# VectorE's operands for attention and routing in PSUM, a ring of three banks for g and u, and the layer norms on ScalarE

### Which function is being tuned?

```python
# x: 16 x 64 x 256, ctx: 16 x 64 x 256; 32 experts, inner width 96, 8 per token
x = x + wkv(w, u, layernorm(x), ctx)
x = x + moe(layernorm(x), gate_w, w_gate, w_up, w_down)
# wkv, along the 64 positions of each sequence and for each channel (without its scaling by a maximum):
#   y = (p + exp(u + k) * v) / (q + exp(u + k));  p, q = exp(w) * p + exp(k) * v, exp(w) * q + exp(k)
# moe: softmax, top 8 of 32, weights divided by their sum; an expert takes at most 512 tokens
#   y_e = (silu(h @ w_gate) * (h @ w_up)) @ w_down, added up with the weights
```

### What does the change do?

- The exponentials of the keys are written twice, to SBUF (`keys`) and in place over the transposed keys in PSUM. The products with the values, the numerators and the denominators are written in place in PSUM. A scan reads one operand in PSUM and writes to SBUF.
- A column of padding in front of each sequence goes; the first position's output is taken straight from the value.
- The routing weights take the logits' place in PSUM; the rest of the splitting of later tiles is in PSUM too.
- The layer norms are applied by ScalarE as x * rstd + offset; GpSimd computes the offset beside rstd.
- g and u share a ring of three banks, in the place of two for g and one for u. g of step n waits for t of step n - 2, u of step n for Silu of step n - 1.

```diff
-        y_ps, g_ps, u_ps, w_ps = bank[0:2], (bank[2], bank[6]), bank[3], bank[4]
+        y_ps, w_ps = bank[0:2], bank[4]
+        ring = (bank[2], bank[3], bank[6])
+        def g_ps(k):
+            return ring[2 * k % 3]
+        def u_ps(k):
+            return ring[(2 * k + 1) % 3]
...
-        ranks_ps = [bank[4][:, 0:(HT + 1) * E], bank[7][:, 288:288 + 2 * E]]
+        ranks_ps = [bank[7][:, 0:(HT + 1) * E], bank[7][:, 288:288 + 2 * E]]
...
+        def pairs(ps, n):
+            return ps[:, 0:n * PAIRS * S].rearrange("p (b s) -> p b s", s=S)
+        den_ps = [pairs(ps, n) for ps, n in zip(k_ps, (NT, NT, 1))]
+        num_ps = [pairs(ps, n) for ps, n in zip(v_ps, (NT, NT, 1))]
+        wts = [ps.rearrange("p (n e) -> p n e", e=E) for ps in logits_ps]
+        rest = [first_rest, bank[7][:, 448:448 + E].rearrange("p (n e) -> p n e", e=E)]
...
                 pool.wait_ge(var_ready, norm + 1)
-                pool.tensor_tensor(rstd[u.slot][:], var[u.slot][:], neg_half[:, 0:u.tiles], ALU.pow).then_inc(rstd_ready, 1)
+                if u.slot == 2 and u is not early:
+                    if norm is u.first_norm:
+                        pool.wait_ge(h_normed, u.n)
+                    else:
+                        pool.wait_ge(k_normed, u.n + 1)
+                chain.link(pool.tensor_tensor(rstd[u.slot][:], var[u.slot][:], neg_half[:, 0:u.tiles], ALU.pow))
+                pool.tensor_tensor(offset[u.slot][:], neg_mean[u.slot][:], rstd[u.slot][:], ALU.mult).then_inc(rstd_ready, 1)
...
             def exps(u):
                 act.wait_ge(k_turned if u.slot < 2 else v_turned, u.n + 1)
-                per, cols = u.tiles * BPT, u.tiles * P
-                for k in range(KT):
-                    fr = k_ps[u.slot][:, k * cols:(k + 1) * cols].rearrange("p (b s) -> p b s", s=S)
-                    last = nc.scalar.activation(keys[u.slot][:, k * per:(k + 1) * per, 1:], fr, ACT.Exp,
-                                                bias=shift[:, k:k + 1])
+                per = u.tiles * BPT
+                for to in (keys[u.slot], den_ps[u.slot]):
+                    for k in range(KT):
+                        rows = slice(k * per, (k + 1) * per)
+                        last = nc.scalar.activation(to[:, rows, :], den_ps[u.slot][:, rows, :], ACT.Exp, bias=shift[:, k:k + 1])
+                    if to is keys[u.slot]:
+                        last.then_inc(weights_ready, 1)
                 last.then_inc(keys_ready, 1)
+            def norm_apply(u, src, ready, norm):
+                act.wait_ge(rstd_ready, norm + 1)
+                for t in range(u.tiles):
+                    tile = u.tile + t
+                    last = nc.scalar.activation(normed[u.slot][:, t, :], src[:, bass.ds(tile, 1), :] if u.slot == 2 else src[:, tile, :],
+                                                ACT.Identity, bias=offset[u.slot][:, t:t + 1], scale=rstd[u.slot][:, t:t + 1])
+                last.then_inc(ready, 1)
+            def norm_x(u):
+                act.wait_ge(x_landed[u.slot], 32 if u.slot == 0 else 16)
+                norm_apply(u, x_sb, k_normed, u.first_norm)
+            def norm_h(u):
+                norm_apply(u, x1, h_normed, u.second_norm)
...
+                    if front and k == (1 if first_turn else 0):
+                        norm_x(front)
+                    if front and k == TURN_STEPS - 1:
+                        norm_h(front)
...
-            def project(n, half, part, slot, j, odd, group):
+            def project(n, half, part, slot, j, group):
                 tokens = slice(half * HALF, (half + 1) * HALF)
-                ps, ready = ((g_ps[odd], g_ready), (u_ps, u_ready))[part]
-                if part == 1:
-                    pe.wait_ge(t_ready, n + 1)
-                elif not isinstance(n, int) or n >= 2:
-                    pe.wait_ge(s_ready, n - 1)
+                ps, ready = ((g_ps(j), g_ready), (u_ps(j), u_ready))[part]
+                if part == 0 and (not isinstance(n, int) or n >= 2):
+                    pe.wait_ge(t_ready, n)
+                elif part == 1 and (not isinstance(n, int) or n >= 1):
+                    pe.wait_ge(s_ready, n)
...
-                by_decay = flat(factors[0 if s < 2 else 1][:])
+                by_decay = factors[0 if s < 2 else 1][:]
+                q, p = den_ps[s], num_ps[s]
+                dve.wait_ge(v_turned, u.n + 1)
+                link(nc.vector.tensor_scalar(by_row(mixed[s])[:, :, 0:1], p[:, :, 0:1], -1.0 if s < 2 else 1.0, None, ALU.mult))
+                dve.wait_ge(weights_ready, u.n + 1)
+                weighed = chain.add(nc.vector.tensor_tensor(p, keys[s][:], p, ALU.mult))
                 dve.wait_ge(keys_ready, u.n + 1)
-                dve.wait_ge(v_turned, u.n + 1)
-                v = v_ps[s][:, 0:KT * u.tiles * P].rearrange("p (b s) -> p b s", s=S)
-                nc.vector.tensor_scalar(values[s][:, :, 0:1], v[:, :, 0:1], SEED, None, ALU.mult)
-                weighed = chain.add(nc.vector.tensor_tensor(values[s][:, :, 1:], keys[s][:, :, 1:], v, ALU.mult))
                 dve.wait_ge(factors_ready, 2 * KT + 1)
-                q_done = chain.add(nc.vector.tensor_tensor_scan(flat(state[s][:, 1]), by_decay, flat(keys[s][:]), 0.0, ALU.mult, ALU.add))
+                q_done = chain.add(nc.vector.tensor_tensor_scan(flat(state[s][:, 1]), flat(by_decay), flat(q), 0.0, ALU.mult, ALU.add))
                 chain.wait(weighed)
-                p_done = chain.add(nc.vector.tensor_tensor_scan(flat(state[s][:, 0]), by_decay, flat(values[s][:]), 0.0, ALU.mult, ALU.add))
-                for to, now, before, done in ((den, keys, state[s][:, 1], q_done), (num, values, state[s][:, 0], p_done)):
+                p_done = chain.add(nc.vector.tensor_tensor_scan(flat(state[s][:, 0]), flat(by_decay), flat(p), 0.0, ALU.mult, ALU.add))
+                for now, before, done in ((q, state[s][:, 1], q_done), (p, state[s][:, 0], p_done)):
                     chain.wait(done)
                     for k in range(KT):
                         rows = slice(k * per, (k + 1) * per)
-                        last = nc.vector.scalar_tensor_tensor(out=to[s][:, rows, :], in0=now[s][:, rows, 1:], scalar=gain[:, k:k + 1],
-                                                              in1=before[:, rows, 0:S], op0=ALU.mult, op1=ALU.add)
-                    if to is den and s < 2:
+                        last = nc.vector.scalar_tensor_tensor(out=now[:, rows, 1:], in0=now[:, rows, 1:], scalar=gain[:, k:k + 1],
+                                                              in1=before[:, rows, 0:S - 1], op0=ALU.mult, op1=ALU.add)
+                    if done is q_done and s < 2:
                         last.then_inc(den_ready, 1)
                     else:
-                        done = chain.add(last)
-                return done
...
             def mix(u):
                 s = u.slot
+                inverse = inv[s][:]
                 if s < 2:
-                    y = keys[s][:, :, 1:]
                     dve.wait_ge(inv_ready, u.n + 1)
-                    link(nc.vector.tensor_tensor(y, den[s][:], inv[s][:], ALU.mult))
-                    link(nc.vector.scalar_tensor_tensor(out=den[s][:], in0=y, scalar=2.0, in1=inv[s][:],
+                    link(nc.vector.tensor_tensor(den_ps[s], den_ps[s], inverse, ALU.mult))
+                    link(nc.vector.scalar_tensor_tensor(out=inverse, in0=den_ps[s], scalar=2.0, in1=inverse,
                                                         op0=ALU.subtract, op1=ALU.mult))
-                nc.vector.tensor_tensor(mixed[s][:].rearrange("p (b s) -> p b s", s=S), num[s][:], den[s][:],
+                nc.vector.tensor_tensor(by_row(mixed[s])[:, :, 1:], num_ps[s][:, :, 1:], inverse[:, :, 1:],
                                         ALU.mult).then_inc(mixed_ready, 1)
...
             bonus_parts()
-            for u in first_units:
-                norm_x(u)
             stats_x(early)
             recur(first_units[0])
-            norm_x(early)
             recur(first_units[1])
             for u in first_units:
                 mix(u)
             add_mixed(*first_units)
             in_hand = recur(early)
-            for u in first_units:
-                norm_h(u)
             dve.wait_ge(gate_hi_ready, 1)
             nc.vector.tensor_tensor(gate_lo[:], gate_sb[:], gate_hi[:].bitcast(F32), ALU.subtract).then_inc(gate_ready, 1)
...
```

More of the change, by code:

```diff
@@ L18 @@
 LIMIT = 60.0
-SEED = 2.0 ** -56
 class Chain:
@@ L70, in program @@
     NT = 2
-    SP1 = S + 1
     CAP = 2 * (T * TOP // E)
@@ L112, in program @@
         gain = sb("gain", [P, KT])
-        factors = [sb(f"factors{i}", [P, n * BPT * KT, SP1]) for i, n in enumerate((NT, 1))]
+        factors = [sb(f"factors{i}", [P, n * BPT * KT, S]) for i, n in enumerate((NT, 1))]
         gate_sb = sb("gate_sb", [P, KT, E])
@@ L133, in program @@
         var, rstd = sets("var", lambda n: [P, n]), sets("rstd", lambda n: [P, n])
```

(111 more changed lines are left out.)

### What does the profiler show before the change?

The page is one execution under the profiler, slowest core; times in us unless marked ns, Lnnn a source line. Parts: engine busy times, 40 slices in busy tenths (PEclk is TensorE's granted clock), DMA queues, the critical chain, the costliest instruction groups (busy, mean ns, idle before and its releaser), DMA issues.

```text
span 299.5 us, 3887 instructions
## 1 busy us (share of the span) xinstructions
PE 255.4 (85%) x1077; PEld 194.1 (65%) x1077; DVE 169.9 (57%) x341; ACT 134.5 (45%) x211; POOL 168.3 (56%) x128
## 2 busy tenths in 40 slices
PE   5253889599399985999769997999999999999993
PEld 1222376487277764777548875787877878778772
DVE  5899956838965399544996438231533233223333
ACT  3442033293325833267334764254535635454421
POOL 5090100666445664466546776385878678786730
PEclk9956889989879995799979998899999999999999
DMA  6926000006005060140502314413250605430002
GB/s 200 291 76 158 0 2 0 0 1 165 14 0 158 0 175 2 27 131 0 158 0 64 94 46 114 102 57 87 73 146 12 160 12 146 101 126 0 0 2 71
DMA packets 39326, 22.23 MB, mean 74 GB/s; under 512 B 34192, under 2 KB 37264, under 8 KB 39312
## 3 DMA queue, kind: packets, MB, share of 16 engines
q1 hardware_dynamic: 38464, 21.63, 26.6%
q10 hardware_dynamic: 848, 0.43, 0.6%
HBM read 21.01 MB, written 1.05 MB: 74 GB/s over the span
## 4 chain that ended last, share of the span: by engine, by line
PE 58%; DVE 24%; issue 11%; DMA 2%; POOL 2%; ACT 1%; SPq 0%; DVEq 0%; POOLq 0%; ACTq 0%
PE bank L632 35%; PE bank L650 6%; PE bank L651 6%; PE bank L654 6%; DVE rest L943 2%; DMA x_sb<-in_x_dram 2%; DVE num L845 2%; DVE t_sb L977 2%; DVE den L845 2%; DVE state L840 2%; DVE den L856 2%; DVE state L838 1%; DVE t_sb L983 1%; DVE parts L939 1%; PE bank L639 1%
## 5 line engine op out<-in xcount | busy, mean ns | idle before, releaser
L323 POOL TENSOR_TENSOR wlo<-raw,whi 128x768 fp32r<-128x768 f32 x48 | 97.3, 2030 | 13.1 <-ACT whi L455 13.1
L348 POOL TENSOR_TENSOR t_lo<-t_sb,t_hi 128x512 fp32r<-128x512 f32 x47 | 61.0, 1297 | 72.6 <-ACT t_hi L481 72.6
L632 PE MATMUL bank<-h_hi,whi 128*128 128x512 f32 x192 | 82.9, 432 | 9.4 <-DVE t_sb L983 9.4
L977 DVE TENSOR_TENSOR t_sb<-bank,s_sb 128x512 f32<-128x512 f32 x48 | 33.2, 691 | 91.2 <-ACT s_sb L476 57.7
L481 ACT ACTIVATE t_hi<-t_sb 128x512 fp32r<-128x512 f32 x48 | 30.3, 631 | 111.1 <-DVE t_sb L983 111.1
L632 PE MATMUL bank<-h_lo,whi 128*128 128x512 f32 x192 | 79.0, 412 | 0.0
L632 PE MATMUL bank<-h_hi,wlo 128*128 128x512 f32 x192 | 78.9, 411 | 0.0
L455 ACT ACTIVATE whi<-raw 128x768 fp32r<-128x768 f32 x48 | 52.6, 1099 | 10.0 <-PE bank L654 6.7
L632 PEld LDWEIGHTS bank<-h_hi,whi 128*128 128x128 f32 x192 | 37.8, 197 | 19.1 <-DVE t_sb L983 11.2
L632 PEld LDWEIGHTS bank<-h_hi,wlo 128*128 128x128 f32 x192 | 38.0, 198 | 9.3
L632 PEld LDWEIGHTS bank<-h_lo,whi 128*128 128x128 f32 x192 | 37.9, 197 | 8.0
(11 more groups left out here) (113 smaller groups left out, 214.3 us busy)
## 6 DMA issues: line engine op xcount, KB each, us to landing
raw<-in_L_ffn_w_gate_dram SPq DMA_DIRECT2D x16, 384.0 KB, 3.9
raw<-in_L_ffn_w_up_dram SPq DMA_DIRECT2D x16, 384.0 KB, 4.9
raw<-in_L_ffn_w_down_dram SPq DMA_DIRECT2D x16, 384.0 KB, 5.0
out_dram<-x SPq DMA_DIRECT2D x4, 256.0 KB, 3.5
x_sb<-in_x_dram SPq DMA_DIRECT2D x1, 512.0 KB, 7.0
ctx_tile<-in_ctx_dram SPq DMA_DIRECT2D x4, 128.0 KB, 4.4
x_sb<-in_x_dram SPq DMA_DIRECT2D x1, 256.0 KB, 3.2
ctx_sb<-in_ctx_dram SPq DMA_DIRECT2D x1, 256.0 KB, 4.7
```

Source lines behind the costliest of these rows:

```text
L323: pool.tensor_tensor(split_view(wlo, slot, part), raw_parts(slot, part), split_view(whi, slot, part).bitcast(F32), ALU.subtract).then_inc( ...
L348: pool.tensor_tensor(t_lo[k % 2][:], t_sb[:], t_hi[k % 2][:].bitcast(F32), ALU.subtract).then_inc(t_lo_ready, 1)
L632: last = nc.tensor.matmul(ps[:], up_weight(w, slot, part, k, j), h[:, k, tokens], start=(i == 0), stop=(i == len(terms) - 1))
L977: nc.vector.tensor_tensor(t1_sb[:], w_ps[:], s_sb[:], ALU.mult).then_inc(t1_ready, 1)
```

### How fast was the old version?

| | |
|---|---|
| time, median of 3 runs | 302.23 us (300.11 to 303.28) |
| the profiled execution | 300.93 us, of which span 299.5 us |
| mean granted TensorE clock | 0.924 |
| TensorE busy | 255.4 us (85%) |
| VectorE busy | 169.9 us (57%) |
| ScalarE busy | 134.5 us (45%) |
| GpSimd busy | 168.3 us (56%) |
| VectorE, product `t_sb` with u in PSUM, 128x512, L983 | 48 times, mean 691 ns |

### Did it help?

The kernel now needs 5.7% less time.

The kernel went from 302.04 us (median of 4 runs, 300.11 to 303.28) to 285.26 us (4 runs, 283.15 to 288.52): ratio 0.943, 95% interval 0.935 to 0.951, so 5 to 6.5% faster. The profiled executions have spans of 299.5 and 281.7 us. Two landmarks cut them in three: the first product `t_sb` from u (50.1 us before, 43.8 after) and the copy of the first half's output (191.1 and 173.4). The copies of the second half start at 294.2 and 276.4. The gains are taken from the unrounded starts.

The account below looks back on a forecast made before the run. The prediction had TensorE setting the pace through the first half, fed late by VectorE. From 302 us it took 10 for waits, 4 for the clock and 4 for the start, and added 1 for exponentials: 285 us, range 276 to 297.

Parts of the forecast that it names:

- The main cause: First half: VectorE feeds TensorE late, its all-SBUF instructions stretching beside GpSimd; a PSUM operand for scans, gain sums, routing avoids it.
- One of the two rows that it rested on: VectorE's stretched instructions: one scan of 520 columns at 1878 ns against 693 for 260; the other, a 32-column subtraction, 1950.
- The stretching per turn: VectorE in the first half: PSUM operands take an estimated 4 to 5 us of stretching from each turn.
- The ring lets the u product start before the previous t_sb is made, so the 9.4 us shrink further.: TensorE's 9.4 us wait for t_sb over the run; an earlier u product was to shrink it further, without its own price.
- The waits: TensorE's waits for t_sb (9.4 us) and the routing parts (6.5 us): 10 of 15.9 us counted as removed.
- The norms: Taken off VectorE; with shorter scans, norms on ScalarE were to take about 4 us off the start.
- The prediction's strongest way to the slower side: ScalarE waits in norms for GpSimd's rstd, delaying Silu and t_hi 1.5 us twice a turn; PSUM no shorter: 306 us; slower 0.06.
- The clock: TensorE's granted clock, 0.74 between 110 and 130 us, was to fall less often, for 4 us.
- The sum: Whole kernel: 302 - 10 - 4 - 4 + 1 = 285 us.
- The start: VectorE busy 14.32 of 15 us; shorter scans and norms on ScalarE take about 4 us off, exponentials give back 1.
- the second half: Expert products with nothing beside them, TensorE busy 20.00 of 20 us at clock 1.00: claimed to stay as it is.
- The 1 us for the added exponentials: In the start, the added exponentials were to give back 1 us of the 4 us gain.

### Why was the prediction right, and in which steps it was not?

The prediction said 285 us, from 276 to 297, and 285.26 was measured (302.04 before). By step:

- **The main cause was right.** The gain comes from VectorE's operands in PSUM. The prediction said that VectorE's SBUF instructions grow while GpSimd works, and that a PSUM operand stops it. With GpSimd's subtractions cut to 8 columns and all operands left in SBUF, the 32-column subtraction fell from 1972 to 195 ns, a scan from 1727 to 672, a norm from 1920 to 413. With the operands alone moved to PSUM, no ring and the norms left on VectorE, the kernel took 279.2 us (ratio 0.924): that part is the whole gain, and 6 us more. With the operands put back in SBUF and the other two parts kept, it took 308.4 us, slower than before.
- **One of the two rows that it rested on was misread.** It took a mean for one instruction: a scan of 520 columns at 1878 ns against 260 columns at 693, which is half the work. The 1878 ns are the mean of 1.23 us without GpSimd beside it and 2.52 us with it, and that pair is the better sign of the stretching.
- **By the Trainium skill** (SBUF — State Buffer, § SBUF: two separate sides) VectorE and GpSimd share one pair of ports that is an exclusive lock, held for the whole instruction; VectorE needs it in a two-port mode, or with two SBUF inputs when the GpSimd instruction reads SBUF. The trace agrees: the two gain sums of `num` that began 0.24 us behind GpSimd's 2.22 us subtraction ended 0.41 us behind its end. They have two SBUF inputs before and one after; the second scan of that step after, with one too, took 0.66 us under GpSimd's work from 68.20 to 69.49 us.
- **The stretching per turn** was estimated at 4 to 5 us. VectorE was busy 93.2 us over the first half of the loop before and 74.2 with the operands alone: 19.0 us over four turns, 4.75 each. Right.
- **The step that failed: "The ring lets the u product start before the previous t_sb is made, so the 9.4 us shrink further."** With the ring undone, so two banks for g and one for u as before, the changed kernel took 285.2 us, as with it (285.3). Once the scan step is 6.0 us long in place of 8.7, little of the wait for `t_sb` is left without a ring: 1.3 us in four times with only the ring undone, 1.1 us in three with the operands alone. And with VectorE still late, the wait stood elsewhere: with the operands in SBUF and ring and norms in place TensorE waited 0 for `t_sb`, but 14.5 us for the routing parts (6.5 before) and 6.6 for `mixed`. How much of that is the ring's doing stays open, as the ring was not run by itself.
- **The waits** were counted at 10 of 15.9 us. In the loop those for `t_sb` and the parts fell from 15.9 to 1.0 us, but the wait for the norm, which the prediction gave no price, rose by 6.6. TensorE's idle time over the first half fell by 7.8 us, from 20.4 to 12.7.
- **The norms were counted as a gain and are a loss.** Their move to ScalarE, with GpSimd's offset behind rstd, cost 6.0 us where nothing else differs and there is no ring (285.2 against 279.2 us, ratios 0.946 and 0.924), and 5 us by the ratios with the ring (0.943 and 0.926, intervals that overlap by their ends). In the profiled executions without the ring it brings the first `t_sb` forward, from 49.1 to 46.6 us, and costs more in the loop, whose first half takes 128.9 us for 121.4. The prediction's strongest way to the slower side had ScalarE standing in its norms for GpSimd, 1.5 us twice a turn, and delaying Silu and t_hi. That came true in part: ScalarE stood idle 9.6 us in six times for GpSimd's offset, 4.3 us of it before the first norm and in the later turns 1.5 us at one norm and 0.4 at the other, and the step with the latter takes 5.6 us where it takes 4.6 with the operands alone. But what it held up most were the keys' transposes on TensorE, by 10.7 us in the loop (4.1 before, 6.3 with the operands alone). In the first turn of the changed kernel GpSimd is done with the offset at 50.2 us, and ScalarE, in order, comes to the norm at 53.37, behind t_hi and a weight split. Here is ScalarE, then TensorE:

```profile
51.70 0.63 ACT L531 ACTIVATE t_hi<-t_sb 128x512 fp32r<-128x512 f32 x1 [1.37 <-DVE t_sb L1025]
52.23 1.23 ACT L500 ACTIVATE whi<-raw 128x768 fp32r<-128x768 f32 x1
53.37 0.58 ACT L440 ACTIVATE normed<-x_sb,offset,rstd 128x256 f32<-128x256 f32 x1
```

```profile
47.54 0.51 PE L626 MATMUL bank<-ident,normed 128*128 128x128 f32 x2 [0.24 <-ACT normed L440]
54.01 0.70 PE L604 MATMUL bank<-ident,normed 128*128 128x128 f32 x2 [5.96 <-ACT normed L440]
```

- **The norm itself is longer on ScalarE**, 583 to 602 ns against 412 on VectorE when nothing stretches it. By the Trainium skill (ScalarE: Activation LUTs, § What ACT_TABLE_LOAD costs) an activation takes 186 ns and 0.833 ns a column, and about 93 ns more for each operand that is a pointer; for 256 columns, scale and bias that is an estimated 585 ns, and the trace agrees.
- **The clock.** 4 us were counted. TensorE's busy time over the first half fell from 120.6 to 117.0 us for the same products, so the clock gave 3.5 us (granted 0.92 for 0.90). More was to be had: with the operands alone the busy time was 113.6 us and the clock 0.97. In the changed kernel each long wait for the norm was followed by a slow stretch: 0.51 from 54.0 to 61.5 us, behind the wait of 5.96 us, 0.72 from 87 to 93 us and 0.69 from 119 to 130 us behind the other two.
- **The sum was right by luck, because its errors cancelled.** The start gave 6.4 us where 4 less 1 were counted, the loop 11.4 where 10 and 4 were, the second half nothing, as said. Of the start's 6.4 us, 3.5 are there with the ring undone as well. The other 2.8 go with the clock: from 32 to 44 us it was 1.00 in the changed kernel's profiled execution and 0.72 in that with the ring undone, while the two kernels' times are equal. The 1 us for the added exponentials no run shows by itself. Within the loop the operands alone gave 19.6 us (141.0 to 121.4), and the norms and the ring together took 8.2 back; without the ring the norms took 7.5.

### What carries over to other kernels?

Where VectorE works beside GpSimd, look for instructions whose time does not fit their columns (1950 ns for 32), and lay one operand in PSUM where it is made there anyway. Look at the single instructions and not at their mean, which can hold a free one and a stretched one. No work had to be dropped here; the keys' exponentials are even written twice. Take a bundle of changes apart even when it is faster: here one of three carried all, one did nothing that could be measured, and one cost 5 to 7 us. Before a small operation goes to an engine that is idle half of the time, look at what stands ahead of it in that engine's order and who waits for its result, and not at the busy share.

### What did the runs show that was not expected?

- The stretch goes to whichever instruction is there. With the operands alone in PSUM, the scans in the start took 1.2 us each, but the norm of the early tile, still in SBUF, ran into GpSimd's weight split and took 2.19 us where it had taken 0.40; the first `t_sb` came only 1.0 us sooner (49.1 for 50.1).
- GpSimd pays as well. Its three subtractions in the start took 7.69 us before, 5.79 after and 5.85 with the operands alone, with the same shapes.
- A wait of TensorE can cost twice. Behind the 5.96 us wait the granted clock from 54.0 to 61.5 us was 0.51, which is the level of 1.2 GHz. Products followed each other every 0.43 us there, and every 0.23 us at full clock, so the 7.5 us held an estimated 3.5 us of lost time (7.5 x 0.20 / 0.43).
- The routing's operands, instructions of 32 columns, were worth 14 us when they alone were moved to PSUM; their unstretched length is 0.2 us each. Size says nothing of what an instruction can hold up.
